# Stage 2: every other bank's residual added by TensorE and taken out by ScalarE; wide additions; in stage 3 a product that writes the high half as well

### What does this kernel compute?

```python
# x: (4, 128, 128, 128) f32
def L0(x):                         # x is group-normed
    gate_A, gate_B = sigmoid(circular_conv7x7(x, gA)), sigmoid(circular_conv7x7(x, gB))
    a_t = A_kernel_at_its_place * gate_A       # nonzero in 7 x 7 pixels only
    b_t = circular_conv7x7(x, B) * gate_B
    h = scan of 8 equal steps: h = (1 - sigmoid(a_t)) * h + sigmoid(a_t) * (softplus(b_t) + 1e-6)
    return h @ W_out + b_out
x = x + L0(group_norm(x))
# then a 2D LSTM over the 128 x 128 grid; all cells of a diagonal are independent
f0 = sigmoid(pf0 + h_up @ uf0); f1 = sigmoid(pf1 + h_left @ uf1); s = h_up + h_left
i = sigmoid(pi + s @ ui); o = sigmoid(po + s @ uo); g = tanh(pc + s @ uc)
c = f0 * c_up + f1 * c_left + i * g
h = o * tanh(c)                    # p* = group_norm(x) @ w* + b*
x = x + h
```

### Which lines change?

In stage 2 the loops over images are written out. The first bank of a chunk gets bias and residual from VectorE in one operation of 512 elements, with the residual laid out on the host to match. For the second bank TensorE adds the residual by a matmul with the identity, and ScalarE adds the bias and writes the bank into the skewed image. VectorE takes the statistics of both banks and aggregates each image when it is complete. In stage 3, in the steps after which TensorE takes h_up and h_left itself, VectorE multiplies o by tanh(c) twice, first into the 16 bit high half and then into the f32 rows, where it rounded the f32 product before. The memsets of the h rows go from VectorE to GpSimd.

```diff
# stage 2, TensorE, per chunk n
-                        for half in range(2):
-                            bank = (2 * chunk + half) % BANKS
-                            pe.wait_ge(y_used, 2 * n + (half + 1 + GRANT - BANKS))
-                            pe.matmul(ps[bank][:], w_plain[:], h_in[chunk % RING][:, 2 * half:2 * half + 2, :],
-                                      start=True, stop=True).then_inc(y_done, 1)
+                bank = 2 * n % BANKS
+                if n >= 2:
+                    pe.wait_ge(by_vector, n - 1)
+                pe.matmul(ps[bank][:], w_plain[:], by_row(h_in[s][:, 0:2, :]), start=True, stop=True
+                          ).then_inc(y_done, 1)
+                if n >= 2:
+                    pe.wait_ge(by_scalar, n - 1)
+                pe.matmul(ps[bank + 1][:], w_plain[:], by_row(h_in[s][:, 2:4, :]), start=True, stop=False)
+                pe.wait_ge(x_loaded[s], 16 * (n // RING + 1))
+                pe.matmul(ps[bank + 1][:], keep["eye"][:], x_in[s][:, 2 * TILES:4 * TILES], start=False, stop=True
+                          ).then_inc(y_and_x, 1)
# stage 2, ScalarE
+                for half in [1]:
+                    act.wait_ge(y_and_x, n + 1)
+                    act.activation(target(b, chunk, half).rearrange("p u j t -> p u (j t)"),
+                                   ps[(2 * n + half) % BANKS][:].rearrange("p (u m) -> p u m", u=NT),
+                                   ACT.Identity, bias=bias[:, 0:1]).then_inc(by_scalar, 1)
# stage 2, VectorE
-                            for j in range(2):
-                                out = target(image, chunk, half, j)[:, :, 0, :, 0]
-                                at = (2 * half + j) * TILES
-                                op = dve.scalar_tensor_tensor(
-                                    out=out, in0=ps[unit % BANKS][:, j * TILES:(j + 1) * TILES].rearrange(
-                                        "p (u t) -> p u t", t=NT),
-                                    scalar=bias[:, 0:1],
-                                    in1=x_in[s][:, at:at + TILES].rearrange("p (u t) -> p u t", t=NT),
-                                    op0=ALU.add, op1=ALU.add)
+                dve.scalar_tensor_tensor(
+                    out=target(b, chunk, 0).rearrange("p u j t -> p u (j t)"),
+                    in0=ps[2 * n % BANKS][:].rearrange("p (u m) -> p u m", u=NT), scalar=bias[:, 0:1],
+                    in1=x_in[s][:, 0:2 * TILES].rearrange("p (u m) -> p u m", u=NT),
+                    op0=ALU.add, op1=ALU.add).then_inc(by_vector, 1)
+                if chunk:
+                    dve.wait_ge(by_scalar, n)
+                    bank_stats(b, chunk - 1, 1)
+                dve.wait_ge(by_vector, n + 1)
+                bank_stats(b, chunk, 0)
+                if chunk == CHUNKS - 1:
+                    dve.wait_ge(by_scalar, n + 1)
+                    bank_stats(b, chunk, 1).then_inc(image_stats, 1)
+                    aggregate(b)
# stage 3
+        def rounded_product(k):
+            return steps[k][0] + 1 < DIAGS and not summed(k)
# GpSimd
+            for s in range(H_SLOTS):
+                pool.memset(h_rows[s][:], 0.0).then_inc(h_cleared, 1)
# VectorE
-            for t in (cell[0], cell[1], h_split[0], h_split[1], hsum, h_rows[0], h_rows[1]):
+            for t in (cell[0], cell[1], h_split[0], h_split[1], hsum):
                 dve.memset(t[:], 0.0)
+                if rounded_product(k):
+                    dve.tensor_tensor(h_split[d % 2][:, 0, b0:b1, here], o, t, ALU.mult).then_inc(h_done, 1)
-                dve.tensor_tensor(h_here(k), packed(gates[k % 2][:, 3], k), packed(tanh_c[k % 2], k),
-                                  ALU.mult).then_inc(h_done, 1)
-                if d + 1 < DIAGS:
-                    dve.wait_ge(h_done, H_STEP * k + H_OUT)
+                dve.tensor_tensor(h_here(k), o, t, ALU.mult).then_inc(h_done, 1)
+                if d + 1 < DIAGS and not rounded_product(k):
+                    dve.wait_ge(h_done, h_at(k))
                     dve.tensor_scalar(h_split[d % 2][:, 0, b0:b1, here], h_here(k), GRID, GRID,
                                       ALU.add, ALU.subtract).then_inc(h_done, 1)
```

More of the change, by code:

```diff
@@ L88, in kept_buffers @@
         "w_bias": sb("gate_w_bias", [P, NSIG * P], BF16),
+        "eye": sb("eye", [P, P]),
     }
@@ L120, in stage1 @@
         w_max = sb("w_max", [P, 4])
-        eye = sb("eye", [P, P])
+        eye = keep["eye"]
         max_diag = sb("max_diag", [P, P])
@@ L529, in stage2 @@
         y_done = sem("y_done")
-        y_used = sem("y_used")
+        y_and_x = sem("y_and_x")
+        by_vector = sem("by_vector")
+        by_scalar = sem("by_scalar")
+        bias_ready = sem("bias_ready")
         folded = sem("folded")
+        image_stats = sem("image_stats")
+        image_aggr = sem("image_aggr")
         stat_ps = sem("stat_ps")
@@ L538, in stage2, with by_row @@
         block = ctx.enter_context(nc.Block())
-        GRANT = 2 * RING
         IMAGES = 2
-        TURNS = B // IMAGES
+        def by_row(pair):
+            return pair.rearrange("p j (u t) -> p u j t", t=NT)
         def patches_before(chunk):
@@ L546, in stage2, with target @@
         PATCHES = patches_before(CHUNKS)
+        def target(b, chunk, half):
+            i, j = chunk // 2, chunk % 2 * CHUNK + 2 * half
+            start = (i + j) * HW + i
+            rows = skewed[b % IMAGES][:, start:start + HW * HW].rearrange("p (u r t i) -> p u r t i", r=T, t=NT, i=T)
+            return rows[:, :, 0:2, :, 0]
         @block.sync
@@ L556, in _ @@
             sp.dma_start(b_col[:], b_out).then_inc(small_loaded, 16)
[L557 to L567, removed]
+            for n in range(B * CHUNKS):
+                b, chunk = divmod(n, CHUNKS)
+                s = n % RING
+                if n >= RING:
+                    sp.wait_ge(by_vector, n - RING + 1)
+                    sp.wait_ge(by_scalar, n - RING + 1)
+                sp.dma_start(h_in[s][:], conv[:, chunk * CHUNK:(chunk + 1) * CHUNK, b, :]).then_inc(h_loaded[s], 16)
+                sp.dma_start(x_in[s][:], x_res[b, :, chunk * CHUNK * TILES:(chunk + 1) * CHUNK * TILES]
+                             ).then_inc(x_loaded[s], 16)
         @block.tensor
@@ L573, in _ @@
             pe.matmul(small_ps[:, 0:1], w_plain[:], eps_col[:], start=True, stop=True).then_inc(bias_ps, 1)
[L574 to L582, removed]
-                        for half in range(2):
-                            bank = (2 * chunk + half) % BANKS
-                            pe.wait_ge(y_used, 2 * n + (half + 1 + GRANT - BANKS))
-                            pe.matmul(ps[bank][:], w_plain[:], h_in[chunk % RING][:, 2 * half:2 * half + 2, :],
-                                      start=True, stop=True).then_inc(y_done, 1)
+            for n in range(B * CHUNKS):
+                b, chunk = divmod(n, CHUNKS)
+                s = n % RING
+                if corner_phases(chunk) is None:
+                    pe.wait_ge(h_loaded[s], 16 * (n // RING + 1))
+                else:
+                    pe.wait_ge(patched, b * PATCHES + patches_before(chunk) + 1)
+                bank = 2 * n % BANKS
[9 more added lines that the diff above has]
+                          ).then_inc(y_and_x, 1)
             pe.wait_ge(stat_step, 1)
@@ L597, in _ @@
             pool.wait_ge(factor_ready, 1)
[L598 to L615, removed]
+            for n in range(B * CHUNKS):
+                b, chunk = divmod(n, CHUNKS)
+                s = n % RING
+                phases = corner_phases(chunk)
+                if phases is None:
+                    continue
+                hold(pool, h_loaded[s], 16 * (n // RING + 1), held)
+                th, row, j0, col, count, tw = phases
+                k = 2 * (b * PATCHES + patches_before(chunk))
+                cell = h_in[s][:, j0:j0 + count, (th + tw) % NT * NT + th]
+                fac = factor[:, row, col:col + count, b]
+                pool.tensor_scalar(cell, cell, SCAN_EPS, None, ALU.add).then_inc(patch, 1)
+                pool.wait_ge(patch, k + 1)
+                pool.tensor_tensor(cell, cell, fac, ALU.mult).then_inc(patch, 1)
+                hold(pool, patch, k + 2, held)
+                pool.tensor_scalar(cell, cell, SCAN_EPS, None, ALU.subtract).then_inc(patched, 1)
             pool.wait_ge(var_ready, 1)
@@ L629, in _ @@
             act.activation(cc[:], a, ACT.Sigmoid, scale=-1.0).then_inc(corner_sig, 1)
-            for b in range(B):
+            act.wait_ge(bias_ready, 1)
+            for n in range(B * CHUNKS):
+                b, chunk = divmod(n, CHUNKS)
                 image = b % IMAGES
-                act.wait_ge(y_used, GRANT + (b + 1) * UNITS)
+                if chunk == 0 and b >= IMAGES:
+                    act.wait_ge(stored[image], 16 * 4 * (b // IMAGES))
+                for half in [1]:
[3 more added lines that the diff above has]
```

(70 more changed lines are left out.)

### What did one profiled run look like?

The page is one execution under the profiler, slowest core; times in us unless marked ns, Lnnn a source line. Parts: engine busy times, 40 slices in busy tenths (PEclk is TensorE's granted clock), DMA queues, the critical chain, the costliest instruction groups (busy, mean ns, idle before and its releaser), DMA issues.

```text
span 2132.1 us, 51085 instructions
## 1 busy us (share of the span) xinstructions
PE 1807.2 (85%) x20317; PEld 1346.7 (63%) x20317; DVE 1802.6 (85%) x5257; ACT 1161.6 (54%) x2377; POOL 287.5 (13%) x384
## 2 busy tenths in 40 slices
PE   6999999994654643779998999999999999999874
PEld 3444444441111111678998889988899888999763
DVE  4999998984978878688889999999999999888874
ACT  2677676664000001566766666666666666666653
POOL 3344343431111100000000000000000000000000
PEclk9999999997977876699999999999999999999985
DMA  7767767643798895864554433332233334335445
GB/s 298 283 256 276 271 257 287 229 182 140 268 353 326 293 354 165 171 114 91 100 94 96 97 78 81 80 77 57 53 68 68 65 72 86 63 68 92 75 69 110
DMA packets 214616, 333.71 MB, mean 157 GB/s; under 512 B 133745, under 2 KB 170993, under 8 KB 208241
## 3 DMA queue, kind: packets, MB, share of 16 engines
q1 hardware_dynamic: 195760, 238.51, 33.8%
q0 software_dynamic: 16896, 66.85, 17.1%
q10 hardware_dynamic: 1728, 25.17, 2.8%
HBM read 187.69 MB, written 133.96 MB: 151 GB/s over the span
## 4 chain that ended last, share of the span: by engine, by line
DVE 41%; PE 9%; ACT 7%; issue 3%; POOL 0%; DVEq 0%; ACTq 0%
PE gates_ps L954 8%; DVE kept L1062 7%; ACT tanh_c L1039 6%; DVE h_rows L1094 6%; DVE cell L1080 6%; DVE h_split L1107 5%; DVE h_split L1098 5%; DVE kept_sum L1067 4%; DVE new L1073 4%; DVE hsum L1117 3%; ACT gates L1028 1%; PE gates_ps L961 1%; POOL h_rows L923 0%; DVE h_rows L1049 0%; ACT cand L1031 0%
## 5 line engine op out<-in xcount | busy, mean ns | idle before, releaser
L954 PE MATMUL gates_ps<-x_split,gate_w_split 128*128 128x26 f16 (+48 forms) x7350 | 524.8, 222 | 3.3 <-issue 3.3
L954 PE MATMUL gates_ps<-h_split,gate_w_split 128*128 128x28 f16 (+46 forms) x7422 | 445.0, 210 | 66.5 <-DVE h_split L1098 59.5
L238 PE MATMUL conv_ps<-x_in,toep 128*128 128x512 f32 x1024 | 458.3, 601 | 9.2 <-POOL x_in L217 8.5
L954 PEld LDWEIGHTS gates_ps<-x_split,gate_w_split 128*128 128x128 f16 x7350 | 458.0, 98 | 9.1 <-issue 3.6
L954 PEld LDWEIGHTS gates_ps<-h_split,gate_w_split 128*128 128x128 f16 x7422 | 373.4, 98 | 92.1 <-DVE h_split L1098 80.0
L1039 ACT ACTIVATE tanh_c<-cell 128x36 f32<-128x36 f32 (+31 forms) x490 | 155.0, 316 | 409.4 <-DVE cell L1080 406.6
L1028 ACT ACTIVATE gates<-gates_ps,ps_scale 128x144 f32<-128x144 f32 (+31 forms) x490 | 339.9, 694 | 53.5 <-PE gates_ps L954 49.4
L238 PEld LDWEIGHTS conv_ps<-x_in,toep 128*128 128x128 f32 x1024 | 189.8, 190 | 231.2 <-issue 218.6
L586 PE MATMUL y_ps<-h_in,w_plain 128*128 128x512 f32 x256 | 168.5, 768 | 126.1 <-POOL h_in L615 67.8
L954 PE MATMUL gates_ps<-hsum,gate_w_split 128*128 128x154 f16 (+60 forms) x2169 | 219.4, 245 | 28.3 <-DVE hsum L1117 22.9
L1062 DVE TENSOR_TENSOR kept<-gates,cell 128x72 f32<-128x72 f32 (+31 forms) x490 | 211.3, 431 | 26.7 <-ACT gates L1028 24.4
(11 more groups left out here) (105 smaller groups left out, 1949.4 us busy)
## 6 DMA issues: line engine op xcount, KB each, us to landing
x_in<-x_tiles SPq DMA_DIRECT2D x32, 2312.0 KB, 8.6
out<-h_rows POOLq DMA_DIRECT2D x31, 2048.0 KB, 14.2
conv_scratch<-soft SPq DMA_DIRECT2D x32, 1024.0 KB, 5.0
h_in<-conv_scratch SPq DMA_DIRECT2D x64, 512.0 KB, 3.6
xr_in<-x_res SPq DMA_DIRECT2D x64, 512.0 KB, 4.4
toep<-toeplitz SPq DMA_DIRECT2D x32, 512.0 KB, 9.5
out<-skewed ACTq DMA_DIRECT2D x8, 2048.0 KB, 17.3
out<-skewed_last ACTq DMA_DIRECT2D x4, 2048.0 KB, 17.4
```

Of the source, the lines that this page charges most:

```text
L238: mm = pe.matmul(conv_ps[m % CONV_RING][:, bb * TILES:(bb + 2) * TILES], toep[g % SLOTS][:, c, right, :], rhs, start=(right == 0), stop=(r ...
L954: return pe.matmul(gate_ps[g], w_split[:, w_half, part, GATES.index(g), :], rhs, start=start, stop=stop, skip_group_check=True)
```

### What were the times without the change?

| | us |
|---|---|
| Time of the kernel, median of 3 | 2134.61 |
| Profiled execution, its own time | 2133.91 |
| Its span in the profile | 2132.1 |
| TensorE matmul busy | 1807.2 (85%) |
| VectorE busy | 1802.6 (85%) |
| ScalarE busy | 1161.6 (54%) |
| GpSimd busy | 287.5 (13%) |

### What did the forecast say?

The prediction took VectorE to set stage 2's pace and TensorE to idle in stage 3 for the rounding of h. Sum: 2135 - 39 (stage 2) - 7 (passage into stage 3) - 25 (stage 3) = 2064 us, range 2022 to 2104.

### Did it help?

New time over old: 0.9676, so faster.

The changed kernel takes 2065.26 us (median of 4 runs, 2064.92 to 2066.89) against 2134.6 us; the ratio is 0.9676 with a 95% interval of 0.966 to 0.9693. The span of the profiled execution fell from 2132.1 to 2063.2 us, by 68.9 us.

| part of the span | before, us | after, us | gain, us |
|---|---|---|---|
| stage 2, first addition's start to last addition's end | 293.2 | 240.5 | 52.7 |
| from there to the start of the first tanh(c) of stage 3 | 23.8 | 16.8 | 7.0 |
| stage 3, first to last tanh(c) | 1271.9 | 1262.8 | 9.2 |

What follows compares the result with a forecast made beforehand.

Steps and rivals of the forecast that it cites:

- three operations of 512 elements take 3.2 us a chunk: Stage 2, VectorE: two statistics and a wide addition at 1.06 us each, 3.2 instead of 3.9 us; 64 chunks give 45 us.
- the stalls lengthen by about 2 us each: Stage 2: the three stalls after finished images each grow about 2 us, buffered chunks being used up sooner; 39 us remain.
- the transfers have to bring 328 GB/s, below the 413 seen: Stage 2 loads: 1.05 MB must come in 3.2 us, 328 GB/s, which is below the 413 seen.
- TensorE with six passes stays below VectorE: Stage 2: TensorE's six passes of 0.43 us a chunk instead of four take 2.6 us, less than VectorE's chunk.
- The rival: Stage 2: TensorE's clock falls, six passes take 5.2 us a chunk, kernel about 2186 us; slower given 0.05.
- about 7 us at the passage into stage 3: Into stage 3: two memsets of 3.5 us leave VectorE's path and three of four aggregations its tail, about 7 us.
- 0.1 us in each of 248 steps, 25 us: Stage 3, 11 to 72 columns: the directly produced rounded half saves a net 0.1 us a step, 25 us over 248 steps.

### Why the total was right and two of its three terms were not

**What made the kernel faster: one PSUM bank in two no longer goes through VectorE.** Where VectorE set the pace of stage 2, a chunk went from 3.92 to 2.93 us between its additions, 64 x 0.99 = 63 us; 10.7 us of that were lost at the images' ends and at the start, and stage 2 went from 293.2 to 240.5 us. With both banks left on VectorE in the wide form, and everything else as in the changed kernel, stage 2 took 288.6 us and the kernel 2113.35 us. So 48.1 of the 52.7 us, of a gain of 69 us in all, come from TensorE's identity matmul and ScalarE's addition. The width of the addition brings little: with the first bank in two narrow operations the kernel took 2068.45 us, and a chunk 2.96 us.

**The forecast's sum: 39 + 7 + 25 = 71 us. Measured: 52.7 + 7.0 + 9.2 = 68.9 us.** That the 2064 us forecast met the 2065.26 us measured is luck: two terms missed in opposite directions, by 14 and by 16 us.

**Step "three operations of 512 elements take 3.2 us a chunk": mis-sized.** It priced the new schedule by the durations of single records, 3 x 1.06 us, and the old one by its overlapped distance of 3.9 us. The records of neighbouring operations overlap in the new one too: they start 0.96 to 0.98 us apart though they last 1.06 to 1.14 us, and a chunk takes 2.93 us. That is 0.27 us a chunk, 64 x 0.27 = 17 us too few. The Trainium skill, VectorE: DVE Perf Modes, sections "The DRAIN you can't avoid" and "Two Vector instructions with no wait between them", says that a next operation that is not held, that is, not kept back until every earlier one has finished, starts earlier than the emptying of the pipeline; the overlap in the trace, 0.1 to 0.2 us a pair, agrees.

**Step "the stalls lengthen by about 2 us each": right, 2.2 us each.** VectorE's idle time in the three stalls grew from 42.6 to 49.2 us. While an image of 8 MB is stored, the transfers run at 412 GB/s and the loads queue behind it, and the four buffered chunks are used up in 4 x 2.93 us instead of 4 x 3.92 us. What the forecast put at nothing are the other 4 us of the 10.7: the aggregation that moved into the end of an image costs 1.25 us there, 3.8 us for three, and VectorE idled 1.6 us longer in its first chunk (the measured stretch also ends about 1 us earlier within its last chunk). The Trainium skill, DMA: Bandwidth & Descriptors, section "Where 436 GB/s comes from", puts the ceiling of the ports at 435 GB/s; the 412 GB/s lie below it, and whether this ceiling sets them no run here shows. A kernel without these stores was not tried, so that the stalls are the stores' doing is read from the traces alone.

**Step "the transfers have to bring 328 GB/s, below the 413 seen": right, but with less to spare than it says.** At 2.93 us a chunk they have to bring 358 GB/s. Between stalls they brought 370 GB/s, and from 624 to 638 us TensorE waited for the load of every chunk and started one every 2.75 to 2.82 us. So the loads alone came about 0.13 us a chunk faster than VectorE used them up: by this estimate a still faster VectorE would gain at most some 64 x 0.13 = 8 us before the loads hold it up.

**Step "TensorE with six passes stays below VectorE": right.** 6 x 0.43 = 2.58 us against 2.93 us. The rival, a fall of the clock to its lower level and 5.2 us a chunk, came about only in the stalls and in the first chunk behind each. Between 610 and 640 us the granted clock was 1.00, TensorE having been busy 29.86 of 30 us. In the stall of 24 us, in which TensorE had 8.04 us of work, it was 0.80 on average, and it was still 0.50 when work began again at 604 us: until 607 us the passes were 0.85 us apart, and VectorE waited 0.42 us more. In the kernel before, with TensorE busy 12.81 of 20 us, the granted clock was 0.91 in VectorE's steady stretch as well, without effect on VectorE's pace.

**Step "about 7 us at the passage into stage 3": right there, from terms that were not, and partly given back.** The way from the last addition to the first tanh(c) shrank by 7.0 us. The two memsets took 8.5 us of VectorE's timeline and not 2 x 3.5 us, since it idled 0.80 us ahead of each; but without them VectorE waits 3.13 us for ScalarE's normalised rows, so that only 5.3 us came of it. The rest comes mostly from the three aggregations that left the tail. By these rows moving them gained nothing in all, as they cost 3.8 us within stage 2; a kernel with all four in the tail was not tried. With the memsets back on VectorE, the first 36 steps were 3.7 us shorter, and the kernel took 2067.82 us, which can't be told from the changed kernel. In the changed kernel, which starts stage 3 5.3 us earlier, the 9th step waits 1.1 us longer for rows that are loaded while 8 MB are stored; the 17th step is 2.1 us longer by a pause of TensorE whose cause stays open.

**Step "0.1 us in each of 248 steps, 25 us": wrong.** The size of the effect was right where it acts, 0.11 to 0.12 us with 22 or 23 cells on the diagonal and 0.08 us on average from 24 to 56. But it was multiplied by all the steps with the new product. Over the steps from 56 to 73 cells on the diagonal, and back, nothing was gained (83.7 us before, 84.1 after, and 82.1 against 82.0): TensorE has 43 matmuls a step there and is busy without a gap, so an earlier h only waits. The kernel before shows it in windows that could have been read beforehand (stretch, length, busy us of TensorE first, and the granted clock third from the end):

```profile
918.00:930.00 12.00, 8.86 (x301) 8.20 (x301) 9.47 (x54) 8.17 (x31) 1.20 (x1) 1.00 0.92 170
...
950.00:1010.00 60.00, 56.27 (x1331) 52.13 (x1327) 51.16 (x249) 41.18 (x133) 2.39 (x2) 1.00 0.55 107
...
1050.00:1110.00 60.00, 60.00 (x1046) 60.00 (x1044) 52.04 (x196) 42.23 (x105) 1.20 (x1) 1.00 0.44 79
```

At some 26 cells TensorE is busy 74% of the time, at 33 to 50 cells 94%, and from 58 cells on 100%. With the rounding put back alone the kernel took 2077.46 us and stage 3 1276.3 us instead of 1262.8, so the product is worth 9 to 13.5 us, by the ratios or by the traces. Stage 3 as a whole gained less, 9.2 us, because with the rounding as before it was 4.4 us longer than in the kernel before; 3.3 us of that lie in the first 36 steps.

### What carries over to other kernels?

Price an engine that is never idle by the distance between starts in its timeline, on both sides of the sum; a forecast that takes the old schedule by distances and the new one by durations comes out too small. Multiply a gain per step only by the steps in which the engine that waits for it has idle time: a table of windows by width would have cut 248 steps to the 180 with at most 55 cells. When a stage starts sooner, look at which transfer its first steps wait for, because that one doesn't start sooner by as much as the engines do. And work moved out of a tail, as the aggregations here, is only a gain if the engine that does it has idle time at its new place.

### What did the runs show of the hardware?

- On VectorE an operation of 512 f32 elements out of PSUM and two of 256 cost nearly the same between starts: 0.96 us for the wide one, 1.00 us for the two together.
- Small operations on VectorE (44 to 46 columns) start 0.13 us apart when the second doesn't read the first's output, and 0.22 to 0.24 us apart when it does and waits for its semaphore.
- An f32 matmul with an identity takes the same two passes of 0.43 us for 512 columns as any other at the upper clock (0.85 us a pass at the lower one); ScalarE takes out a bank of 512 f32 columns, with bias, in 1.19 us, and has time for it, being busy 79.6 of 241 us.
- GpSimd cleared the two h row buffers, 2 x 4096 f32 elements a partition, in 6.96 us. On VectorE the records of the two last 3.47 us each, but they start 4.28 us apart, and the two take 8.5 us with the idle time ahead of each.

The last two rows read from the changed kernel, ScalarE's group in stage 2 and then GpSimd's timeline:

```profile
L653 ACT ACTIVATE skewed<-y_ps,bias 128x512 f32<-128x512 f32 x32 | 38.0, 1188 | 75.6 <-PE y_ps L603 73.4 <-issue 2.3
```

```profile
777.46 6.96 POOL L962 MEMSET h_rows<- 128x4096 f32 x2 [0.49 <-POOLq L485]
```
